# A fused image network on eight cores: the first attention's scores all computed ahead of its transposes, with the input loaded first

## The chip, the cores and the metric

The kernel runs on the 8 cores of one Trainium2 chip. Every core runs the same program on its own half of one of four images, and no core waits for another. A core has a matmul engine (TensorE, "PE" in the profile), a vector engine (VectorE, "DVE"), a scalar engine (ScalarE, "ACT"), a general engine (GpSimd, "POOL"), and SyncE ("SP"), which here only issues DMAs. Each engine works through its own list of instructions in order, and engines wait for each other by semaphores. The number that counts is the device time of the slowest core, in microseconds (us).

## The reference

Four blocks follow one another on an input of 4 images, 32 channels, 56 x 56 pixels. Only the first lines of the first block are touched by the change: an attention inside windows of 7 x 7 pixels.

```
def window_attention(x, wq, wk, wv, wo, go, bo):      # MID = 16, WIN = 7
    Qw = to_win(conv(xp, wq)); Kw = to_win(conv(xp, wk)); Vw = to_win(conv(xp, wv))
    attn = softmax(einsum('bci,bcj->bij', Qw, Kw) * SCALE, axis=-1)      # 49 x 49 per window
    ow = einsum('bij,bcj->bci', attn, Vw)
    return bn(conv(out, wo), go, bo, 1e-05)           # out: the windows put back in place
x = window_attention(x, wq, wk, wv, wo, go, bo) + x
t = softmax(conv(x, wt, pad=1), axis=1)               # 8 gates
x = silu(bn(conv(t, wp), gp, bp, 0.001)) + x
... # then depthwise and pointwise convolutions, three residual steps, a second
... # attention over 3 x 3 neighbours, and a last block with a table activation
```

## The kernel before

The whole network runs in one launch, with all weights in SBUF. Each core holds its half image as four parity planes of 28 x 28 points on 4 x 32 partitions. For the first attention the pixels are stored window by window (`x_windows`, tile `xwin`): 16 window positions in each of four bands ("quarters") of the image, 64 windows in all, 49 pixels each.

The work around the change, in the order of PE's list:

- Seven idle matmuls on zeros (L526), whose result nobody reads. Then the product of the key and query weights (L532), which needs the 10 KB `qk_weights`. DVE copies it to `qk_product` (L993, four copies).
- Two more idle matmuls, then the projection of the windows by that product (L520), in two halves (PSUM banks 0 and 1). Each half needs its half of `x_windows`. ACT (L1346) and DVE (L1000) copy the results to `kvz`, where ACT has already put the value weights (L1340, from `wv_quadrants`).
- Four groups of four window positions. `scores(i)` (L554) makes group i's scores and values in two PSUM banks: 4 and 5 for even groups, 6 and 7 for odd ones. DVE takes row maxima (L1016), subtracts them (L1020), sums the exponentials (L1007), inverts (L1029) and multiplies (L1031). ACT makes the exponentials (L1356) and copies the values out of PSUM (L1361, four copies, semaphore `s_v`).
- `turn_probs(i)` (L566) transposes the probabilities with the identity matrix. ACT copies them out (L1367, `t_ev`). `attend(g)` (L580) multiplies them with the values, and ACT copies that out (L1372, `pv_ev`).
- `project_out` (L601) applies `wo`. DVE adds the input (L1040), and then the gate's convolution starts with L630. From there on nothing is changed, so the start of L630 serves as the end of the stage.

A score group can be written only when the group two before it has been read out of the same banks. That is why `scores(2)` and `scores(3)` stand between the transposes:

```
if i >= 2:
    pe.wait_ge(S["s_sub"], i - 1)
    pe.wait_ge(S["s_v"], 4 * (i - 1))
```

On the DMA side SP issues `qk_weights`, the two halves of `x_windows`, `vectors`, two more copies of the input, and then ten packs of weights. ACT issues `wv_quadrants` and the identity. In the trace an f32 matmul appears as two records, so a group's four matmuls count as 8, and an entry such as "x16" of L554 is two groups.

Of the kernel before, what the change touches and what calls it, by code (L numbers as in the profile page):

```python
# [28 lines left out]
MID, WIN = CH // 2, 7  # L29
# [8 lines left out]
QUARTERS = 4  # L38
# [3 lines left out]
TOK = WIN * WIN  # L42
GROUPS = NWIN // 4
SLOTS = 2 * QUARTERS
KVW = TOK + MID
TALL = 64 + TOK
# [139 lines left out]
def program(nc, d):  # L186
    ctx = ExitStack()
    with ctx:
# [210 lines left out]
        def _(sp):  # L399

            sp.dma_start(qk_w[:, :], d["qk"]).then_inc(S["in_qk"], 16)
            half = NWIN // 2 * TOK
            sp.dma_start(xwin[:, 0:half], d["xw"][:, 0:half]).then_inc(S["in_xw0"], 16)
            sp.dma_start(xwin[:, half:2 * half], d["xw"][:, half:]).then_inc(S["in_xw1"], 16)
            sp.dma_start(V[:, :], d["vec"]).then_inc(S["in_vec"], 16)
            sp.dma_start(xp[:, :], d["xp"]).then_inc(S["in_xp"], 16)
            sp.dma_start(x_pairs, d["xq"]).then_inc(S["in_xp"], 16)
# [98 lines left out]
        def _(pe):  # L506
# [15 lines left out]
            def idle(n, bk):  # L522


                for _ in range(n):
# [7 lines left out]
                             ).then_inc(S["g_mm"], 1)  # L533
            idle(2, 3)
            pe.wait_ge(S["g_sb"], QUARTERS)
# [4 lines left out]
            def scores(i):  # L540

                pe.wait_ge(S["kv_act"], 2 * (i // 2 + 1))
                pe.wait_ge(S["kv_dve"], 2 * (i // 2 + 1))
                if i == 0:
                    pe.wait_ge(S["kv_v"], QUARTERS)
                if i == GROUPS - 1:
                    pe.wait_ge(S["zero_sx"], 3)
                if i >= 2:
                    pe.wait_ge(S["s_sub"], i - 1)
                    pe.wait_ge(S["s_v"], 4 * (i - 1))  # L550
                for k2 in range(2):
                    for h in range(2):
                        w = 4 * i + 2 * k2 + h
                        mm = nc.tensor.matmul(psum[64 * h:64 * h + 64, 4 + 2 * (i % 2) + k2, 0:QUARTERS * KVW]  # L554
                                              .rearrange("p (b c) -> p b c", b=QUARTERS),
                                              xwin[:, w * TOK:w * TOK + 64], kvz[:, :, w, :], start=True, stop=True,
                                              skip_group_check=True)
                mm.then_inc(S["s_mm"], 1)

            def turn_probs(g):  # L560
# [4 lines left out]
                for n in range(SLOTS // 2):  # L565
                    mm = nc.tensor.transpose(psum[:, g % 2, n * TALL:(n + 1) * TALL],  # L566
                                             sx[0:TALL, g, 2 * n:2 * n + 2, :].rearrange("p s t -> p (s t)"),
                                             ident[0:TALL, 0:TALL])
                mm.then_inc(S["t_mm"], 1)

            def attend(g):

                pe.wait_ge(S["t_ev"], g + 1)
                pe.wait_ge(S["s_v"], 4 * (g + 1))
                if g >= 1:
                    pe.wait_ge(S["pv_ev"], g)
                for k2 in range(2):
                    for h, pair in ((h, pair) for h in range(2) for pair in range(2)):
                        n, c0 = 2 * k2 + pair, (2 * k2 + h) * TOK
                        mm = nc.tensor.matmul(psum[64 * pair:64 * pair + 64, 2, c0:c0 + TOK],  # L580
                                              vb_sb[0:TALL, g, n, h, :], at_sb[0:TALL, g, n, 64 * h:64 * h + TOK],
                                              start=True, stop=True, skip_group_check=True)
                mm.then_inc(S["pv_mm"], 1)

            scores(0)
            scores(1)
            pe.wait_ge(S["in_ident"], 16)

# [3 lines left out]
            def project_out(h, y):  # L592

                pe.wait_ge(S["in_gate"], 16)
                pe.wait_ge(S["pv_ev"], GROUPS // 2 * (y + 1))
                for b in (2 * h, 2 * h + 1):
                    for j, (p, q) in enumerate(PAR):
# [8 lines left out]
            for i in range(GROUPS + 1):  # L606
                if i + 2 < GROUPS:
                    scores(i + 2)
                if i == 1:
                    attend(0)  # L610
                if i < GROUPS:
                    idle(TURN_IDLE[i], 3)
                    turn_probs(i)
# [367 lines left out]
        def _(dve):  # L981
# [28 lines left out]
            for i in range(GROUPS + 1):  # L1010
                if i < GROUPS:
                    bk = 4 + 2 * (i % 2)
                    sv = psum[0:TALL, bk:bk + 2, 0:4 * KVW].rearrange("p n (s c) -> p n s c", c=KVW)
# [306 lines left out]
        def _(act):  # L1320

            act.dma_start(wv_sb[:, :], d["wv4"]).then_inc(S["in_wv"], 16)
            act.dma_start(ident[:, :], d["ident"]).then_inc(S["in_ident"], 16)

# [27 lines left out]
            for i in range(GROUPS + 2):  # L1352
                if i < GROUPS:
                    act.wait_ge(S["s_sub"], i + 1)
                    t = sx[0:TALL, i, :, 0:TOK]
                    nc.scalar.activation(t, t, ACT.Exp, scale=MID ** -0.5).then_inc(S["s_exp"], 1)  # L1356
                    bk = 4 + 2 * (i % 2)
                    for h in range(2):
# [5 lines left out]
                if 1 <= i < GROUPS + 1:  # L1364
                    g = i - 1
                    act.wait_ge(S["t_mm"], g + 1)
                    nc.scalar.copy(at_sb[:, g].rearrange("p n t -> p (n t)"), psum[:, g % 2, 0:4 * TALL]  # L1367
                                   ).then_inc(S["t_ev"], 1)
                if i >= 2:
                    g2 = i - 2  # L1370
                    act.wait_ge(S["pv_mm"], g2 + 1)
                    nc.scalar.copy(owv[:, g2 // 2, 4 * (g2 % 2):4 * (g2 % 2) + 4],  # L1372
                                   psum[:, 2, 0:4 * TOK].rearrange("p (x r c) -> p x r c", x=4, r=WIN)
                                   ).then_inc(S["pv_ev"], 1)
# [366 lines left out]
```

## Time and profile before

| | us |
|---|---|
| median of 3 runs | 152.68 (152.58 to 152.85) |
| the profiled execution's own time | 153.29 |
| its span, on the slowest core (core 4) | 151.3 |
| spans of the 8 cores | 148.0 to 151.3 |
| busy on that core: PE, DVE, ACT, POOL | 129.2, 89.3, 71.3, 33.6 |
| start of L630 on cores 4, 3, 7 | 26.35, 25.14, 24.40 |

The profile shows one execution. The span runs from the first to the last instruction of a core, and the device time of the same execution is 2.0 us longer. The chain of waits follows the work back from the last instruction, each step to what released it. The timeline lists instructions in order of time; where several of a line follow one another they are merged, and a note in brackets gives the idle time of the engine before them and what ended it. The granted clock is 1.00 for 2.4 GHz and 0.50 for 1.2 GHz. It is printed as 1.00 from the start of the program, although the durations of the first matmuls show that the engine has not been raised yet.

### The profile page before, as it was taken

The page shows a single profiled execution, that of the slowest core. Times are in us where ns is not written, and L with a number is a line of the kernel's source. Part 1 is how long each engine was busy: PE and PEld are TensorE (multiplying, and loading weights), DVE is VectorE, ACT ScalarE, POOL GpSimd, SP SyncE. Part 2 cuts the span into 40 slices and gives each one's busy share as a digit, 9 for nine tenths or more (in the row PEclk, how much of TensorE's full clock was granted, in tenths as well). Part 3 has the DMA queues.
Part 4 walks back from the last instruction along what each step waited for, and adds up shares of the span by engine and source line. Part 5 has one row for each costly group of instructions (what it writes and reads, how often), then busy time and mean ns, then how long its engine had stood idle before and what let it go on. Part 6 is the DMA issues. An engine that isn't in the chain of part 4 may idle for free.

```text
span 151.3 us, 3346 instructions; the slowest of 8 cores (148.0 to 151.3 us)
## 1 busy us (share of the span) xinstructions
PE 129.2 (85%) x1393; PEld 68.0 (45%) x1393; DVE 89.3 (59%) x204; ACT 71.3 (47%) x143; POOL 33.6 (22%) x48
## 2 busy tenths in 40 slices
PE   7695988997968788999998779999898899687791
PEld 3232766666424343445437655333435475232250
DVE  6366853074934158695855542947565943796951
ACT  5427481054264559785755275712103605944400
POOL 8454340000000000000003401500582003960300
PEclk9997799999999999999999999999999999999999
DMA  4899900000000000000000000000000000155001
GB/s 88 224 281 294 342 19 4 4 4 2 2 0 4 0 0 0 0 0 0 4 0 4 0 0 4 0 0 0 4 0 0 2 4 0 57 99 113 4 0 53
DMA packets 4510, 6.13 MB, mean 41 GB/s; under 512 B 768, under 2 KB 3344, under 8 KB 4496
## 3 DMA queue, kind: packets, MB, share of 16 engines
q1 hardware_dynamic: 4208, 5.85, 13.8%
q8 instruction: 11, 0.18, 0.5%
q10 hardware_dynamic: 288, 0.07, 0.3%
q14 instruction: 3, 0.02, 0.1%
HBM read 5.52 MB, written 0.40 MB: 39 GB/s over the span
## 4 chain that ended last, share of the span: by engine, by line
PE 56%; DVE 22%; DMA 7%; ACT 6%; issue 3%; SPq 2%; POOL 1%; DVEq 0%; ACTq 0%
PE psum L692 21%; DVE reached L1262 4%; PE psum L514 4%; DMA x_windows<-xw 3%; PE psum L554 3%; DVE near_products L1196 3%; PE psum L897 3%; PE psum L520 2%; PE psum L757 2%; PE psum L630 2%; DMA weighted<-scratch 2%; DMA scratch<-argument 2%; PE psum L846 2%; SPq L420 2%; POOL weighted L483 1%
## 5 line engine op out<-in xcount | busy, mean ns | idle before, releaser
L692 PE MATMUL psum<-keys_and_wv_then_pairs,w_w 128*64 128x392 f32 (+4 forms) x144 | 25.6, 506 | 2.1 <-DVE keys_and_wv_then_pairs L1122 1.5
L692 PEld LDWEIGHTS psum<-keys_and_wv_then_pairs,w_w 128*64 128x64 f32 x144 | 11.6, 135 | 15.8 <-issue 12.9
L897 PE MATMUL psum<-reached,act_tables 128*32 128x392 f16 (+2 forms) x288 | 14.4, 308 | 3.7 <-DVE reached L1262 3.6
L459 POOL COPY map_c<-keys_and_wv_then_pairs 32x392 f32<-32x392 f32 (+1 forms) x8 | 3.0, 369 | 61.4 <-DVE keys_and_wv_then_pairs L1151 61.0
L526 PE MATMUL psum<-idle_zeros 128*128 128x256 bf16 x86 | 13.7, 292 | 1.0 <-DVE table_warmer L983 1.0
L692 PE MATMUL psum<-keys_and_wv_then_pairs,w_dw 128*64 128x336 f32 (+2 forms) x48 | 8.6, 506 | 2.9 <-DVE keys_and_wv_then_pairs L1115 1.8
L897 PEld LDWEIGHTS psum<-reached,act_tables 128*32 128x32 f16 x288 | 5.7, 95 | 10.3 <-DVE reached L1262 6.3
L526 PEld LDWEIGHTS psum<-idle_zeros 128*128 128x128 bf16 x86 | 7.5, 103 | 5.7 <-issue 3.5
L1501 ACT ACTIVATE argument<-psum,vectors 128x392 f16<-128x392 f32 (+2 forms) x6 | 3.0, 531 | 14.8 <-PE psum L867 8.5
L493 POOL TENSOR_SCALAR above_first_break<-argument 128x392 f16<-128x392 f16 (+2 forms) x6 | 7.0, 1186 | 12.7 <-ACT argument L1501 12.7
L1130 DVE TENSOR_SCALAR keys_and_wv_then_pairs<-psum,vectors 64x392 f32<-64x392 f32 (+5 forms) x15 | 8.2, 547 | 2.3 <-PE psum L692 2.1
L1425 ACT ACTIVATE keys_and_wv_then_pairs<-psum,vectors 64x392 f32<-64x392 f32 (+5 forms) x15 | 7.7, 516 | 3.4 <-PE psum L692 3.2
L1445 ACT ACTIVATE keys_and_wv_then_pairs<-psum 64x392 f32<-64x392 f32 (+5 forms) x15 | 6.5, 434 | 4.5 <-PE psum L692 4.3
L554 PE MATMUL psum<-keys_and_wv_then_pairs,x_windows 128*64 128x260 f32 x32 | 6.0, 520 | 2.0 <-DVE scores L1020 2.0
L1262 DVE TENSOR_SCALAR reached<-argument_copies,vectors 128x1568 f16<-128x1568 f16 (+2 forms) x12 | 7.0, 637 | 0.4
L1327 ACT ACT_TABLE_LOAD x5 | 6.4, 1283 | 1.7 <-PEq L1724 1.6
L692 PEld LDWEIGHTS psum<-keys_and_wv_then_pairs,w_dw 128*64 128x64 f32 x48 | 3.9, 135 | 7.3 <-issue 6.4
L1153 DVE TENSOR_SCALAR keys_and_wv_then_pairs<-psum 64x392 f32<-64x392 f32 (+3 forms) x10 | 5.0, 500 | 3.4 <-PE psum L692 3.3
L1521 ACT ACTIVATE reached<-argument_copies,vectors 128x1568 f16<-128x1568 f16 (+2 forms) x4 | 5.2, 1298 | 0.8 <-DVE argument_copies L1254 0.7
L1521 ACT ACTIVATE reached<-weighted,vectors 128x1568 f16<-128x1568 f16 x2 | 3.2, 1608 | 4.5 <-DMA weighted<-scratch 3.3
L846 PE MATMUL psum<-weighted,w_c 128*128 128x420 f32 x12 | 5.1, 533 | 0.2 <-POOL weighted L483 0.2
L554 PEld LDWEIGHTS psum<-keys_and_wv_then_pairs,x_windows 128*64 128x64 f32 x32 | 2.9, 187 | 5.2 <-issue 3.5
(195 smaller groups left out, 238.5 us busy)
## 6 DMA issues: line engine op xcount, KB each, us to landing
weighted<-scratch SPq DMA_DIRECT2D x8, 98.0 KB, 3.0
w_l<-pack_l SPq DMA_DIRECT2D x1, 576.0 KB, 9.6
w_dw<-pack_dw SPq DMA_DIRECT2D x2, 256.0 KB, 8.8
w_gate<-pack_gate SPq DMA_DIRECT2D x1, 464.0 KB, 7.9
x_windows<-xw SPq DMA_DIRECT2D x2, 196.0 KB, 4.3
x_parity<-xp SPq DMA_DIRECT2D x1, 392.0 KB, 5.4
near_products<-xq SPq DMA_DIRECT2D x1, 392.0 KB, 6.7
w_w<-pack_w SPq DMA_DIRECT2D x2, 192.0 KB, 8.9
```

Of the source, the lines that this page charges most:

```text
L493: nc.gpsimd.tensor_scalar(above[:, u, 0:n], xh[:, u, 0:n], BREAKS[0], None, ALU.is_ge).then_inc(S["above"], 1)
L526: nc.tensor.matmul(psum[:, bk, 0:IDLE], zeros[:, 0:128], zeros[:, :], start=True, stop=True)
L554: mm = nc.tensor.matmul(psum[64 * h:64 * h + 64, 4 + 2 * (i % 2) + k2, 0:QUARTERS * KVW] .rearrange("p (b c) -> p b c", b=QUARTERS), xwin[ ...
L692: mm = nc.tensor.matmul(psum[MAIN[h], bk, 0:n * SIDE], w[:, x, h, :], maps[h][:, span(h, first, n, entries), x:x + SIDE], start=(x == 0 an ...
L846: nc.tensor.matmul(psum[:, 6, 0:XW], W["v"], weighted[:, n, :], start=(n == V_ORDER[0]), stop=(n == V_ORDER[-1]), skip_group_check=True).t ...
L897: mm = nc.tensor.matmul(psum[32 * j:32 * j + 32, bk, 0:n], tab[:, coef, s, :], masks[:, u % 2, s, j, 0:n], start=(s == 0), stop=(coef == 0 ...
L1130: op = nc.vector.tensor_scalar(dst, src, bias, 0.0, ALU.add, ALU.max)
L1262: nc.vector.tensor_scalar(masks[:, u % 2, s, :, 0:n], argument_copies(u), vcol(f"t{s}"), None, ALU.is_ge).then_inc(S["mask_set"], 1)
L1327: nc.scalar.activation(warm[:, :], warm[:, :], func)
L1425: op = nc.scalar.activation(dst, src, ACT.Relu, bias=bias)
L1445: op = nc.scalar.activation(dst, src, ACT.Relu if step == STEPS - 1 else ACT.Identity, scale=1.0 / STEPS)
L1521: nc.scalar.activation(masks[:, u % 2, DVE_SETS, :, 0:n], argument_copies(u), ACT.Sign, bias=vcol(f"t{DVE_SETS}")).then_inc(S["sign_set"], 1)
```

## The change

All four calls of `scores` now come one after another, ahead of the first transpose. For that, group 2 gets banks 0 and 1 (which held the projection), and group 3 takes banks 4 and 5 again, after group 0 has been read. The transposes move to banks 2 and 3, the attended values to bank 6, and so `attend(0)` also waits until group 1 has been read from bank 6. Idle matmuls after the first transpose write bank 7 and not bank 3. Between the weight product and the projection there are seven idle matmuls and not two. SP issues the two halves of `x_windows` first and the identity after `vectors`; ACT issues `qk_weights` and then `wv_quadrants`.

```
+SCORE_BANKS = [4, 6, 0, 4]
+TURN_BANKS, ATTEND_BANK = [2, 3], 6
@@ SP
-            sp.dma_start(qk_w[:, :], d["qk"]).then_inc(S["in_qk"], 16)
             half = NWIN // 2 * TOK
             sp.dma_start(xwin[:, 0:half], d["xw"][:, 0:half]).then_inc(S["in_xw0"], 16)
             sp.dma_start(xwin[:, half:2 * half], d["xw"][:, half:]).then_inc(S["in_xw1"], 16)
             sp.dma_start(V[:, :], d["vec"]).then_inc(S["in_vec"], 16)
+            sp.dma_start(ident[:, :], d["ident"]).then_inc(S["in_ident"], 16)
@@ PE
-            idle(2, 3)
+            idle(7, 3)
             pe.wait_ge(S["g_sb"], QUARTERS)
@@ PE, scores(i)
-                if i >= 2:
-                    pe.wait_ge(S["s_sub"], i - 1)
-                    pe.wait_ge(S["s_v"], 4 * (i - 1))
+                if i == 3:
+                    pe.wait_ge(S["s_sub"], 1)
+                    pe.wait_ge(S["s_v"], 4)
@@ PE, attend(g)
-                pe.wait_ge(S["s_v"], 4 * (g + 1))
-                if g >= 1:
+                if g == 0:
+                    pe.wait_ge(S["s_v"], 8)
+                    pe.wait_ge(S["s_sub"], 2)
+                else:
+                    pe.wait_ge(S["s_v"], 4 * (g + 1))
                     pe.wait_ge(S["pv_ev"], g)
@@ PE
-            scores(0)
-            scores(1)
+            for i in range(GROUPS):
+                scores(i)
             pe.wait_ge(S["in_ident"], 16)
@@ PE, project_out
+                if y == 0:
+                    pe.wait_ge(S["s_sub"], GROUPS)
+                    pe.wait_ge(S["s_v"], 4 * GROUPS)
@@ PE
             for i in range(GROUPS + 1):
-                if i + 2 < GROUPS:
-                    scores(i + 2)
                 if i == 1:
                     attend(0)
                 if i < GROUPS:
-                    idle(TURN_IDLE[i], 3)
+                    idle(TURN_IDLE[i], 3 if i == 0 else 7)
                     turn_probs(i)
@@ ACT
+            act.dma_start(qk_w[:, :], d["qk"]).then_inc(S["in_qk"], 16)
             act.dma_start(wv_sb[:, :], d["wv4"]).then_inc(S["in_wv"], 16)
-            act.dma_start(ident[:, :], d["ident"]).then_inc(S["in_ident"], 16)
```

PE's list from the weight product to the second transpose, before. A row is a line of the program with what it writes and reads; `x_windows` and `keys_and_wv_then_pairs` make the scores, `probs_turned` and `values` the attended values:

```order
L532 MATMUL psum<-qk_weights 128x32
L526 MATMUL psum<-idle_zeros 128x256 x2
L520 MATMUL psum<-x_windows,qk_product 128x392 x2
L554 MATMUL psum<-keys_and_wv_then_pairs,x_windows 64x260 x12
L526 MATMUL psum<-idle_zeros 128x256 x2
L566 MATMUL psum<-ident_sb,scores 128x113 x4
L554 MATMUL psum<-keys_and_wv_then_pairs,x_windows 64x260 x4
L580 MATMUL psum<-probs_turned,values 64x49 x8
L526 MATMUL psum<-idle_zeros 128x256 x2
L566 MATMUL psum<-ident_sb,scores 128x113 x4
```

The same stretch of PE's list now (L534 is the weight product, L528 the idle matmuls, L556 the scores, L568 the transposes, L585 the attended values):

```order
L534 MATMUL psum<-qk_weights 128x32
L528 MATMUL psum<-idle_zeros 128x256 x7
L522 MATMUL psum<-x_windows,qk_product 128x392 x2
L556 MATMUL psum<-keys_and_wv_then_pairs,x_windows 64x260 x16
L528 MATMUL psum<-idle_zeros 128x256 x2
L568 MATMUL psum<-ident_sb,scores 128x113 x4
L585 MATMUL psum<-probs_turned,values 64x49 x8
L528 MATMUL psum<-idle_zeros 128x256 x2
L568 MATMUL psum<-ident_sb,scores 128x113 x4
```

The last four score matmuls stood behind the first transpose and now stand ahead of it; the idle matmuls ahead of the projection went from 2 to 7.

The head of SP's list of DMAs before:

```order
L401 DMA qk_weights<-qk 16x160
L403 DMA x_windows<-xw 128x392
L404 DMA x_windows<-xw 128x392
L405 DMA vectors<-vec 128x33
L406 DMA x_parity<-xp 128x784
```

And now:

```order
L404 DMA x_windows<-xw 128x392
L405 DMA x_windows<-xw 128x392
L406 DMA vectors<-vec 128x33
L407 DMA ident_sb<-ident 128x128
L408 DMA x_parity<-xp 128x784
```

The window halves and `vectors` moved up by one place, and everything from `x_parity` on keeps its place, because the identity came in where `qk_weights` went out.

## Rows read from the trace of the kernel before

**Rows 1.** All cores: span and mean granted clock.
```profile
core 3: 150.2 us, clock 1.000
core 4: 151.3 us, clock 0.989
...
core 7: 148.0 us, clock 1.000
```

**Rows 2.** Chain of waits, core 4, first 27 us: start, us, what.
```profile
0.72 0.36 SPq L401
...
1.14 0.41 SPq L403
...
1.61 5.04 DMA x_windows<-xw
...
10.24 0.58 DVE score_rows L1016
...
26.35 3.19 PE psum L630 x72
```

**Rows 3.** Timeline, core 4: start, us, engine, line; in brackets idle before and releaser.
```profile
1.04 1.68 PE L526 MATMUL psum<-idle_zeros 128*128 128x256 bf16 x7 [1.04 <-DVE table_warmer L983]
...
3.04 1.71 ACT L1340 COPY keys_and_wv_then_pairs<-wv_quadrants 32x256 f32<-32x256 f32 x4
...
3.21 0.61 PE L526 MATMUL psum<-idle_zeros 128*128 128x256 bf16 x2
...
4.80 1.65 PE L520 MATMUL psum<-x_windows,qk_product 128*128 128x392 f32 x2 [0.99 <-DMA x_windows<-xw]
...
6.69 1.68 PE L520 MATMUL psum<-x_windows,qk_product 128*128 128x392 f32 x2 [0.24 <-DMA x_windows<-xw]
...
8.29 2.78 PE L554 MATMUL psum<-keys_and_wv_then_pairs,x_windows 128*64 128x260 f32 x16
...
12.07 0.90 ACT L1361 COPY values<-psum 49x64 f32<-49x64 f32 x4
...
13.11 1.79 PE L554 MATMUL psum<-keys_and_wv_then_pairs,x_windows 128*64 128x260 f32 x8 [2.04 <-DVE scores L1020]
...
14.93 0.57 DVE L1016 TENSOR_REDUCE score_rows<-psum 113x8 f32<-113x392 f32 x1 [1.11 <-PE psum L554]
```

**Rows 4.** Line L520, late in the program, core 4: count, duration ns min/median/max, first and last start.
```profile
L520 PE MATMUL psum<-layer_out,w_l x4: 492/492/597, 127.4 to 128.5; 128*128 128x392 f32 x4
```

**Rows 5.** One stretch of core 4: busy time by engine, then granted clock, DMA share, GB/s.
```profile
14.00:15.00 1.00, 1.00 (x6) 0.18 (x3) 0.07 (x1) 0.56 (x3) 0.00 (x0) 0.50 1.04 335
```

**Rows 6.** Timeline, core 7, whose clock did not fall.
```profile
9.76 0.57 DVE L1016 TENSOR_REDUCE score_rows<-psum 113x8 f32<-113x392 f32 x1
...
12.63 1.10 PE L554 MATMUL psum<-keys_and_wv_then_pairs,x_windows 128*64 128x260 f32 x8 [2.03 <-DVE scores L1020]
...
13.76 0.56 DVE L1016 TENSOR_REDUCE score_rows<-psum 113x8 f32<-113x392 f32 x1 [0.42 <-PE psum L554]
...
14.48 0.54 ACT L1367 COPY probs_turned<-psum 128x452 f32<-128x452 f32 x1 [0.35 <-PE psum L566]
...
24.40 0.87 PE L630 MATMUL psum<-map_a,w_gate 128*32 128x196 f32 x16 [0.43 <-DVE map_a L1040]
```

**Rows 7.** Chain of waits, core 3, whose clock did not fall either.
```profile
10.49 0.58 DVE score_rows L1016
...
25.14 1.86 PE psum L630 x39
```

**Rows 8.** DMA issues, core 4: queue, count, KB each, us from issue to landing.
```profile
x_windows<-xw SPq DMA_DIRECT2D x2, 196.0 KB, 4.3
...
ident_sb<-ident ACTq DMA_DIRECT2D x1, 64.0 KB, 3.7
...
wv_quadrants<-wv ACTq DMA_DIRECT2D x1, 8.0 KB, 1.9
qk_weights<-qk SPq DMA_DIRECT2D x1, 10.0 KB, 1.7
```

More of the change, by code:

```diff
@@ L553, in scores @@
                         w = 4 * i + 2 * k2 + h
-                        mm = nc.tensor.matmul(psum[64 * h:64 * h + 64, 4 + 2 * (i % 2) + k2, 0:QUARTERS * KVW]
+                        mm = nc.tensor.matmul(psum[64 * h:64 * h + 64, SCORE_BANKS[i] + k2, 0:QUARTERS * KVW]
                                               .rearrange("p (b c) -> p b c", b=QUARTERS),
@@ L565, in turn_probs @@
                 for n in range(SLOTS // 2):
-                    mm = nc.tensor.transpose(psum[:, g % 2, n * TALL:(n + 1) * TALL],
+                    mm = nc.tensor.transpose(psum[:, TURN_BANKS[g % 2], n * TALL:(n + 1) * TALL],
                                              sx[0:TALL, g, 2 * n:2 * n + 2, :].rearrange("p s t -> p (s t)"),
@@ L579, in attend @@
                         n, c0 = 2 * k2 + pair, (2 * k2 + h) * TOK
-                        mm = nc.tensor.matmul(psum[64 * pair:64 * pair + 64, 2, c0:c0 + TOK],
+                        mm = nc.tensor.matmul(psum[64 * pair:64 * pair + 64, ATTEND_BANK, c0:c0 + TOK],
                                               vb_sb[0:TALL, g, n, h, :], at_sb[0:TALL, g, n, 64 * h:64 * h + TOK],
@@ L1011, in _ @@
                 if i < GROUPS:
-                    bk = 4 + 2 * (i % 2)
+                    bk = SCORE_BANKS[i]
                     sv = psum[0:TALL, bk:bk + 2, 0:4 * KVW].rearrange("p n (s c) -> p n s c", c=KVW)
@@ L1356, in _ @@
                     nc.scalar.activation(t, t, ACT.Exp, scale=MID ** -0.5).then_inc(S["s_exp"], 1)
-                    bk = 4 + 2 * (i % 2)
+                    bk = SCORE_BANKS[i]
                     for h in range(2):
@@ L1366, in _ @@
                     act.wait_ge(S["t_mm"], g + 1)
-                    nc.scalar.copy(at_sb[:, g].rearrange("p n t -> p (n t)"), psum[:, g % 2, 0:4 * TALL]
+                    nc.scalar.copy(at_sb[:, g].rearrange("p n t -> p (n t)"), psum[:, TURN_BANKS[g % 2], 0:4 * TALL]
                                    ).then_inc(S["t_ev"], 1)
@@ L1372, in _ @@
                     nc.scalar.copy(owv[:, g2 // 2, 4 * (g2 % 2):4 * (g2 % 2) + 4],
-                                   psum[:, 2, 0:4 * TOK].rearrange("p (x r c) -> p x r c", x=4, r=WIN)
+                                   psum[:, ATTEND_BANK, 0:4 * TOK].rearrange("p (x r c) -> p x r c", x=4, r=WIN)
                                    ).then_inc(S["pv_ev"], 1)
```

## The prediction

> **What bounds the kernel now.** I read the spans and clocks of all cores first, because the time is that of the slowest core. The cores run alike but end 3.3 us apart, and the slowest, core 4, has a mean clock of 0.989 where core 7, the fastest, has 1.000 [rows 1]. So before any chain there is the question of where the slow cores lose their 3 us.
>
> The chain of waits of core 4 answers where to look. From the start of L630 on the two cores need nearly the same: 151.3 - 26.35 = 124.95 us on core 4, 148.0 - 24.40 = 123.6 us on core 7, and 150.2 - 25.14 = 125.06 us on core 3, whose clock did not fall [rows 1, 2, 6, 7]. The change leaves that part alone. What it touches is the first 26 us.
>
> There the timeline shows three losses. (1) The second window half is issued at 1.61 and is there at 6.65, 5.04 us later [rows 2]; PE projects the halves from 4.80 and 6.69 and is done at 8.37 [rows 3]. (2) After the first two score groups PE stands still for 2.04 us, until 13.11 [rows 3]. The row names DVE as the releaser, but the code also waits there for `s_v`, and the last of ACT's four value copies ends at 12.07 + 0.90 = 12.97, just ahead of 13.11: it is ACT's copies that end this wait. After that pause the granted clock falls to its lower level of 1.2 GHz (0.50 in the stretch from 14 to 15 us) [rows 5], and the group takes 1.79 us where core 7, which stays at 2.4 GHz, needs 1.10 [rows 3, 6]. (3) DVE, which otherwise works through the groups without a pause, then waits 1.11 us for that group's scores; on core 7 it waits 0.42 us [rows 3, 6].
>
> What the fall costs in all is read by comparing cores: from the first row maximum to L630 core 4 takes 26.35 - 10.24 = 16.11 us, core 7 takes 24.40 - 9.76 = 14.64 and core 3 takes 25.14 - 10.49 = 14.65 [rows 2, 6, 7]. That is 1.47 us.
>
> **The change, part by part.**
>
> *Scores ahead (the fall of the clock).* `scores(2)` needs no bank that is in use, so its 1.10 us (at 2.4 GHz) come right behind `scores(1)`, inside the pause. `scores(3)` takes over the wait for `s_v` that `scores(2)` had. The pause is thus cut from about 2.0 to about 0.9 us, and behind it stand 1.10 us of scores, two idle matmuls and the transpose. Nothing is added to PE, only pulled forward. I take it that the clock then stays up: gain 1.47 us on core 4, nothing on core 3. Bounds: 0 (it falls all the same) and 1.47, in which the longer wait (3) of core 4 is already counted.
>
> *Scores ahead (DVE's wait).* `max(2)` now finds its scores ready when DVE comes. On core 7 that frees 0.42 us [rows 6]. Not all of it arrives: PE transposes group 0 no earlier than before, since `scores(3)` stands where `scores(2)` stood, so ACT's copy L1367 stays at 14.48 to 15.02 [rows 6], and ACT can't begin the exponentials of group 2 before that, however early DVE has subtracted their maxima. I take 0.3 us; bounds 0.1 and 0.47.
>
> *The window halves first.* Their issue moves up one place on SP, from 1.14 and 1.61 to 0.72 and 1.14, so 0.42 to 0.47 us [rows 2]. The second half would be there at 6.2. The five idle matmuls eat part of it: seven take 1.68 us [rows 3], so PE is free at 3.21 + 1.68 = 4.89 and not at 3.82. The first projection starts at 4.9 and not 4.80, ends at 6.55, and the second follows at once and not at 6.69. Gain on core 4 0.15 us; on a core whose first half comes late, such as core 3, up to 0.42.
>
> *The five idle matmuls (raising the clock).* The projection's two halves take 1.65 and 1.68 us, in two records each [rows 3]; near the end of the program such a record takes 492 ns, thus 0.98 us a half [rows 4]. So PE still works at its lower level here. It comes up only during the scores; the first two groups take 2.78 us where two at 2.4 GHz take 2 x 1.10 = 2.20 [rows 3, 6]. Now PE works from 1.04 us on with only the short wait for the weight product, and not with another from 3.82 to 4.80. So the clock should rise earlier. Bounds: 0 (no earlier), and 0.58 in the scores plus 3.33 - 4 x 0.492 = 1.36 in the projections, of which the second half's arrival at 6.2 leaves about 1.0 (6.2 + 0.98 = 7.2, where 8.2 stands by the term above). I take 0.4, near the low end, because before the change the high level came only during the scores, after 8.3, and a shift of PE's unbroken work from 4.8 to 3.2 need not bring it ahead of the projection.
>
> *`qk_weights` and `wv_quadrants` on ACT's queue.* This is the cost. `qk_weights` is still issued at 0.72, but now beside the first window half [rows 2]. Before, it was there 1.7 us after issue, and `wv_quadrants` after 1.9, with nothing large beside them; the identity, issued from ACT beside a window half, took 3.7 [rows 8]. For `qk_weights` the bounds are 0 and +2.0 us (3.7 - 1.7). All of a delay counts, because the weight product, its copy and the seven idle matmuls stand behind it. It has a sixth of the identity's bytes and is issued with the first descriptors of the program, so it is nearer to its own row; I take 0.1 us. `wv_quadrants` is issued at about 1.15 and may take 3.7 us, thus 4.85. ACT's four copies of it (1.71 us [rows 3]) then end at 6.6, and its copies of the first projected half, two at about half a us each, near 7.6, ahead of the second projection's end near 8.2: covered by 0.6 us. The identity, now issued fourth on SP, is needed at 14 us, nothing.
>
> A rule speaks against this part. The Trainium skill, "DMA: Bandwidth & Descriptors", section "Queues, rings and completion order", says that each DMA engine takes turns between the queues it has work for, and drains a whole packet of one before it goes to the next. By it moving a load to ACT's queue gives it no lane of its own; it may stand behind a whole packet of the window half. The 3.7 us of the identity beside the 1.9 us of `wv_quadrants` agree with the rule [rows 8]. By it I make the second rival below.
>
> *The other waits.* `attend(0)` waits for group 1's values, but ACT makes these before the copy L1367 that it waited for already; `project_out` waits for group 3's values, which ACT copies before the `pv_ev` it waited for. Nothing either way. POOL's memsets and the weight packs keep their places or move forward.
>
> **Sum.** Core 4: 1.47 + 0.3 + 0.15 + 0.4 - 0.1 = 2.2, so 149.1. Core 3: 0 + 0.3 + 0.42 + 0.4 - 0.1 = 1.0, so 149.2. The slowest core comes to 149.2, 2.1 us less than 151.3. The execution that was profiled took 153.29, so the same one would take 151.2; the median lies 0.61 below it at 152.68, which gives 150.6. I forecast **150.5 us**.
>
> **The rivals.**
>
> - *The clock rises before the projection.* Then up to 1.0 us more is gained there, on all cores; `wv_quadrants` would then bind near 7.6 and leave about 0.6 to 0.8. That gives 149.8 us. For it: PE is busy nearly without a break. Against it: seven idle matmuls and the weight product before 3.8 did not bring it up so far.
> - *`qk_weights` stands behind the first window half* (the rule above). A delay of 1.2 us, a little over the middle of its bounds, holds back everything and lets PE stand idle: 150.5 + 1.2 = 151.7. For it the identity's 3.7 us, against it the small size.
> - *The clock falls anyway*, on at least one of eight cores, for instance between the transposes, which are now spread thinner without scores among them. 150.5 + 1.47 = 152.0.
> - *Slower.* The second rival in full: `qk_weights` lands only with the whole window half, 4.3 us after issue [rows 8] and not 1.7. PE then stands idle until 5.0. From the old landing at 2.42 to the idle matmuls at 3.21 the product takes 0.8 us; with that, seven idle matmuls (1.68) and two projections (3.33) end at 10.8 and not 8.37 [rows 3]. Those 2.4 us are lost with 1.77 gained on core 4, and with just 0.3 gained on core 3: there 150.2 + 2.1 = 152.3 in span, 1.0 above the 151.3 of core 4, or 153.7 us. It decides from a delay of about 2 us on.
>
> **How the numbers follow.** Forecast 0.55; early clock 0.16; weights late by about 1 us 0.12; clock falls 0.07; nothing to be measured 0.05 (losses in the start eat the gains; a change of 0.2%, 0.3 us, is what a measurement can tell); slower 0.05. Faster by over 0.2% thus 0.90, where I round down to 0.88 for what I do not see, same 0.06, slower 0.06. The range reaches from the early clock (149.8, with 0.5 to spare) to the late weights (151.7 and 0.2): 149.3 to 151.9.
>
> **What would show it.** In the new profile: the clock 1.000 on all cores, and spans within about 1.5 us of each other (fall removed). From the first row maximum to L630 about 14.3 us on every core, and no DVE wait before the third maximum. The projection's halves below 1.6 us each, if the clock came earlier. `qk_weights` still 1.7 to 1.9 us to landing; 3 or more proves the second rival, and `wv_quadrants` above 5 shows ACT late. From L630 to the end 124 to 125 us as before; if that moved, the reasons above do not cover it.

## The result and the profile after

The changed kernel took 150.84 us (median of 4 runs, 150.63 to 151.42) beside 152.63 (152.41 to 152.85) for the kernel before: a ratio of 0.9887, with a 95% interval from 0.985 to 0.9924. Timed again later (E9 below) it took 151.25 beside 152.65, a ratio of 0.9919 (0.9887 to 0.9951). So it is faster by 1.1% in the first timing and 0.8% in the second. The forecast was 150.5 in a range of 149.3 to 151.9. A few executions in which half of the chip's cores ran long at a lower clock (the worst is one of E2, 165.64 us) are in the medians below, but not in the ratios, spans and counts.

The execution that was profiled took 150.82 us. The spans and clocks of all its cores, against [rows 1]:

```profile
core 0: 146.9 us, clock 1.000
core 1: 147.8 us, clock 1.000
core 2: 148.7 us, clock 1.000
core 3: 148.2 us, clock 0.998
core 4: 148.5 us, clock 1.000
core 5: 147.6 us, clock 1.000
core 6: 148.1 us, clock 1.000
core 7: 148.0 us, clock 0.999
```

The slowest span went from 151.3 to 148.7, the spans lie within 1.8 us of each other (foretold: about 1.5), and no core's clock fell in the first stage. Core 4, the one whose rows stand ahead of the prediction, reads as follows in the timeline (start, us, engine, line; in brackets idle before and releaser), against [rows 3]:

```profile
3.55 0.63 PE L534 MATMUL psum<-qk_weights 16*128 16x32 f32 x2 [0.83 <-DMA qk_weights<-qk]
4.11 1.67 PE L528 MATMUL psum<-idle_zeros 128*128 128x256 bf16 x7
...
5.41 1.71 ACT L1346 COPY keys_and_wv_then_pairs<-wv_quadrants 32x256 f32<-32x256 f32 x4 [2.29 <-DMA wv_quadrants<-wv]
5.58 2.82 PE L522 MATMUL psum<-x_windows,qk_product 128*128 128x392 f32 x4
...
8.48 2.85 PE L556 MATMUL psum<-keys_and_wv_then_pairs,x_windows 128*64 128x260 f32 x24
9.62 0.57 DVE L1022 TENSOR_REDUCE score_rows<-psum 113x8 f32<-113x392 f32 x1
...
12.49 1.10 PE L556 MATMUL psum<-keys_and_wv_then_pairs,x_windows 128*64 128x260 f32 x8 [1.15 <-ACT values L1367]
13.11 0.56 DVE L1022 TENSOR_REDUCE score_rows<-psum 113x8 f32<-113x392 f32 x1
...
23.98 2.35 PE L636 MATMUL psum<-map_a,w_gate 128*32 128x196 f32 x50 [0.43 <-DVE map_a L1046]
```

From the bottom up: the gate's first matmul (now L636) starts at 23.98 and not 26.35. From the first row maximum to it there are 23.98 - 9.62 = 14.36 us, where [rows 2] gave 16.11. The third row maximum at 13.11 has no bracket: DVE did not wait for it. PE's pause is 1.15 us and not 2.04, and now the row names ACT's value copies as its end. But the head of the stage is not as foretold. The weight product waits 0.83 us for its weights, and so the projection starts at 5.58, 0.8 us later than before, although its windows are there by then. Its four records take 2.82 us and all three score groups 2.85, or 0.95 each, against 2.78 for two: PE came to 2.4 GHz near the end of the projection (in E4 below four such records take 2.98). The loads of the same core, against [rows 8] (queue, count, KB each, us from issue to landing):

```profile
x_windows<-xw SPq DMA_DIRECT2D x2, 196.0 KB, 3.6
ident_sb<-ident SPq DMA_DIRECT2D x1, 64.0 KB, 4.4
qk_weights<-qk ACTq DMA_DIRECT2D x1, 10.0 KB, 2.8
wv_quadrants<-wv ACTq DMA_DIRECT2D x1, 8.0 KB, 4.2
```

The windows gained twice, by an earlier issue and by 0.7 us less on the way; both small loads on ACT's queue lost, 1.1 and 2.3 us, and the value weights are also issued 0.43 us later (at 1.15 us, behind the other load).

### The profile page after: what moved, and what is told of

Read it like the earlier page. It is cut to its first block, busy times and chain, and to the rows that moved or that the text cites. A ratio compares the mean times of both kernels' runs of the same rounds, so it can differ in the third digit from the quotient of the medians.

```text
span 148.7 us, 3357 instructions; the slowest of 8 cores (146.9 to 148.7 us)
## 1 busy us (share of the span) xinstructions
PE 128.0 (86%) x1398; PEld 68.5 (46%) x1398; DVE 89.2 (60%) x204; ACT 71.5 (48%) x143; POOL 33.6 (23%) x48
## 4 chain that ended last, share of the span: by engine, by line
PE 56%; DVE 24%; ACT 7%; issue 4%; DMA 4%; SPq 2%; POOL 1%; DVEq 0%; ACTq 0%
PE psum L698 22%; DVE reached L1268 4%; PE psum L516 4%; PE psum L522 3%; DVE near_products L1202 3%; PE psum L903 3%; PE psum L763 2%; DMA weighted<-scratch 2%; PE psum L636 2%; PE psum L528 2%; DMA qk_weights<-qk 2%; PE psum L852 2%; SPq L422 1%; POOL weighted L485 1%; DVE weighted L1238 1%
## 5 line engine op out<-in xcount | busy, mean ns | idle before, releaser
L528 PE MATMUL psum<-idle_zeros 128*128 128x256 bf16 x91 | 14.5, 296 | 1.0 <-DVE table_warmer L989 1.0
L528 PEld LDWEIGHTS psum<-idle_zeros 128*128 128x128 bf16 x91 | 8.3, 105 | 5.7 <-issue 3.1
L556 PE MATMUL psum<-keys_and_wv_then_pairs,x_windows 128*64 128x260 f32 x32 | 4.7, 441 | 1.2 <-ACT values L1367 1.1
L763 PE MATMUL psum<-keys_and_wv_then_pairs,w_c 128*32 128x112 f32 (+1 forms) x144 | 4.8, 285 | 0.4 <-DVE keys_and_wv_then_pairs L1157 0.4
```

The costliest lines, as they stand in the source:

```text
L528: nc.tensor.matmul(psum[:, bk, 0:IDLE], zeros[:, 0:128], zeros[:, :], start=True, stop=True)
L763: mm = nc.tensor.matmul(psum[32 * j:32 * j + 32, C1_BANKS[k], 0:nr * HALF], c1_w[:, x, h, 32 * (1 - p):32 * (1 - p) + 32], X[h][:, r:r + n ...
```

## The experiments

Each kernel was timed beside the kernel before on the same chip. Besides the time, four numbers of every run are used: the mean of the core spans over its executions, the share of core executions whose mean granted clock was below 0.995 ("fallen"; this counts a fall anywhere in the program, also the late ones of the last section), and from the profile the two parts of the stage, up to the first row maximum and from there to the gate's first matmul. The kernel before, timed with E1 to E4, had a mean span of 149.34 us and 44 of 136 core executions fallen.

| kernel | time, us | ratio to before (95%) | mean core span | fallen | first maximum, mean of 8 cores | from there to the gate |
|---|---|---|---|---|---|---|
| before | 152.63 | | 149.34 | 44 of 136 | 10.14 | 16.1 fallen, 14.65 not |
| changed | 150.84 | 0.9887 (0.985 to 0.9924) | 148.09 | 2 of 32 | 9.48 | 14.35 |
| E1 scores only | 151.22 | 0.9899 (0.9867 to 0.9931) | 148.47 | 0 of 32 | 10.06 | 14.35 |
| E2 pause filled | 152.24 | 0.9963 (0.9942 to 0.9984) | 149.07 | 2 of 72 | 10.09 | 14.65 |
| E3 loads only | 151.86 | 0.9938 (0.9913 to 0.9964) | 148.61 | 16 of 64 | 9.67 | 16.1 and 14.65 |
| E4 two idle matmuls | 151.05 | 0.9889 (0.9852 to 0.9925) | 148.14 | 0 of 32 | 9.46 | 14.35 |
| E5 weights first | 150.51 | 0.9860 (0.9815 to 0.9905) | 147.44 | 0 of 32 | 9.01 | 14.35 |
| E9 changed, again | 151.25 | 0.9919 (0.9887 to 0.9951) | 148.39 | 4 of 48 | 9.48 | 14.35 |
| E10 E5, again | 150.99 | 0.9901 (0.9869 to 0.9934) | 147.88 | 3 of 48 | 9.09 | 14.35 |
| E11 idle matmuls only | 152.74 | 1.0005 (0.9978 to 1.0033) | 149.12 | 47 of 88 | 9.45 | 16.1 and 14.65 |
| E12 all eight banks | 151.09 | 0.9901 (0.9869 to 0.9932) | 147.72 | 13 of 48 | 9.10 | 14.14 |

The last two columns come from one profiled execution of each kernel. The last is the value that most cores show to within 0.02 us (fallen cores 0.07); single cores lie up to 0.45 above it (core 0 of E10, 14.80), and the fallen core of E12 has 15.31.

### E1: the scores moved ahead, nothing else

Banks, order and waits as in the change; loads and the two idle matmuls as before:

```
+SCORE_BANKS = [4, 6, 0, 4]
+TURN_BANKS, ATTEND_BANK = [2, 3], 6
+            for i in range(GROUPS):
+                scores(i)
...
-                if i + 2 < GROUPS:
-                    scores(i + 2)
```

> The kernel before with only the scores moved ahead (banks, order, waits as in the change); loads and the two idle matmuls as before. Theory A (the gain is the clock that no longer falls, and DVE's shorter wait): granted clock 1.000 on all cores, from the first row maximum to the gate's first matmul 14.3 us instead of 16.1 on fallen cores, slowest span near 149.9, time 1.3 us less than before (151.3). Theory B (the gain is in the earlier loads and idle matmuls): time within 0.4 us of before.

151.22 us, 1.4 us less than before. No core fell in 32, and every core shows 14.35 but one at 14.51. Theory A, in its number as well, though the slowest span of the profiled execution was 149.0 and not 149.9. This one part holds most of the gain. In time nothing beyond it is shown: its ratio of 0.9899 lies between the two of the changed kernel, 0.9887 and 0.9919. What the loads and the idle matmuls add can be read only from the spans (148.47 here, 148.09 and 148.39 for the changed kernel) and from the first maximum (10.06 against 9.48).

### E2: PE's pause filled

```
             scores(0)
             scores(1)
+            idle(12, 3)
             pe.wait_ge(S["in_ident"], 16)
```

> The kernel before with 12 idle matmuls between the second and the third score group, and nothing else. They take about 1.3 us at 2.4 GHz and lie inside PE's pause of 2.0 us. Theory A: the clock falls on no core, which is worth 1.47 us on each of the cores where it fell; the slowest core is then one like core 3 of before, 150.2 in span, so 1.1 us less than before (151.5), and DVE's wait for the third group stays at 0.4 us. Theory B: no change.

The timeline of core 7:

```profile
8.58 3.04 PE L554 MATMUL psum<-keys_and_wv_then_pairs,x_windows 128*64 128x260 f32 x16
...
11.56 1.49 PE L526 MATMUL psum<-idle_zeros 128*128 128x256 bf16 x12
...
13.49 1.10 PE L554 MATMUL psum<-keys_and_wv_then_pairs,x_windows 128*64 128x260 f32 x8 [0.45 <-ACT values L1362]
```

The pause is 0.45 us and the third group takes 1.10 and not 1.79. All eight cores need 14.65 us from the first maximum to the gate; none needs 16.1. So matmuls on zeros in the pause keep the clock up, and the fall costs the 1.46 us that the comparison of cores gave. With the pause filled the wait for ACT is seen as it is: the bracket names `values`, L1362. Yet the time fell by only 0.4 us, not 1.1. The time is the slowest of eight cores, and in the runs of this kernel the slowest core, not fallen now, had a span of 150.1 on average, against 150.6 before: it is then another core, in the profiled execution core 7, whose projection started at 5.54 and whose first maximum came at 10.62, against 10.09 in the mean. What one core gains isn't what the chip gains.

### E3: the loads only

```
-            sp.dma_start(qk_w[:, :], d["qk"]) ...            # first on SP
+            sp.dma_start(ident[:, :], d["ident"]) ...        # fourth on SP
-            act.dma_start(ident[:, :], d["ident"]) ...
+            act.dma_start(qk_w[:, :], d["qk"]) ...           # first on ACT
```

> The kernel before with only the order of the loads changed. Theory A: the windows land one to two us earlier, the key and query weights 0.5 to 1.1 us later, so that the projection starts near 4.9 on every core, where it started between 4.3 and 5.9; the clock still falls on about half of the cores; 0.4 us less than before (152.2), because only the late cores gain. Theory B (the loads make the gain): 1 to 1.8 us less.

151.86, 0.8 us less, where theory A said 0.4 and B 1 to 1.8: the direction of A, twice its size. The projection starts at 4.57 to 4.97 on all cores (before: 4.33 to 5.93), and 16 of 64 core executions fell, against 44 of 136 (theory A had said about half). The timeline of core 2, which fell:

```profile
12.55 1.60 PE L554 MATMUL psum<-keys_and_wv_then_pairs,x_windows 128*64 128x260 f32 x8 [1.99 <-DVE scores L1020]
...
14.19 0.57 DVE L1016 TENSOR_REDUCE score_rows<-psum 113x8 f32<-113x392 f32 x1 [0.93 <-PE psum L554]
```

The pause of 1.99 us is there unchanged, and so is DVE's wait of 0.93 us. What the loads gain lies ahead of the first maximum, which comes at 9.67 and not 10.14 in the mean of the cores. On cores 3 and 7, where the value weights took 4.3 and 4.4 us, the first scores waited about 0.7 us for ACT's copies, and the first maximum came late, at 10.33 and 10.40.

### E4: the changed kernel with two idle matmuls

```
-            idle(7, 3)
+            idle(2, 3)
             pe.wait_ge(S["g_sb"], QUARTERS)
```

> The changed kernel with two idle matmuls ahead of the projection and not seven. Theory A: the projection starts when its weights are there, 0.4 us earlier (about 4.95 on a core like core 2 of the changed kernel); the clock rises later, in the scores, which costs up to 0.4 us at the first row maximum; together 0 to 0.3 us less than the changed kernel (150.6 to 150.8). Theory B (the five idle matmuls pay): 0.5 us or more above the changed kernel.

151.05 beside 150.84; mean span 148.14 beside 148.09; first maximum 9.46 beside 9.48. No difference. The projection starts at 4.6 to 5.0 and not 5.0 to 5.6 but then takes 3.0 us, at the lower clock throughout. What the five idle matmuls win in clock they lose in time. Neither theory hit its number (0 to 0.3 less; 0.5 more); the truth lies between.

### E5 and E10: the weights first again

SP issues the key and query weights first, then the two window halves, `vectors` and the identity; ACT issues only the value weights. Seven idle matmuls.

```
+            sp.dma_start(qk_w[:, :], d["qk"]) ...            # ahead of the windows
-            act.dma_start(qk_w[:, :], d["qk"]) ...
```

> The changed kernel, but SP issues the key and query weights first, then the two window halves, vectors and the identity; ACT issues only the value weights. So the identity still stands behind the windows, but the windows are issued as late as before the change. Theory A (the windows landed late before the change because the identity was loaded beside them, not because of their own place): they land 2.6 to 3.3 us after issue, the weights 1.6 to 1.8 after, the projection starts at 4.9 on every core (end of the seven idle matmuls), 0.1 to 0.7 us earlier than with the change: 150.5. Theory B (the place of the windows made it): they land 4 us and more after issue, the projection starts as in the kernel before, 4.3 to 5.9: 151.2, as with the scores alone.

150.51, the mean span 0.65 us below that of the changed kernel. The loads of core 4, and its projection:

```profile
x_windows<-xw SPq DMA_DIRECT2D x2, 196.0 KB, 3.5
...
wv_quadrants<-wv ACTq DMA_DIRECT2D x1, 8.0 KB, 2.2
qk_weights<-qk SPq DMA_DIRECT2D x1, 10.0 KB, 1.7
```

```profile
3.21 1.67 PE L529 MATMUL psum<-idle_zeros 128*128 128x256 bf16 x7
4.67 3.02 PE L523 MATMUL psum<-x_windows,qk_product 128*128 128x392 f32 x4
```

The weights are back at 1.7 us, and PE of this core works from 1.04 us on without a hole. On the windows theory B was nearer: over the eight cores they land 3.5 to 4.1 us after issue, as against 3.6 to 5.3 before and 2.6 to 3.6 with the change. In the means of the cores that is 3.85, 4.33 and 3.05 us: about 0.5 comes with the identity gone from beside them, and 0.8 with their place ahead of the weights. But that earliness was of little use to the changed kernel, which had to wait for its weights. The projection starts at 4.54 to 5.19, and the time is that of theory A, though its reason was the smaller part.

The comparison was repeated, both kernels on one chip:

> The kernel of e5 once more (weights first on SP, seven idle matmuls) beside the changed kernel. Theory A (the weights' delay of 0.5 to 1.1 us is what the new load order loses, and putting them first gives it back): 0.3 us less than the changed kernel, 150.5. Theory B (the difference of 0.3 us between the two was the chip's or the rounds'): within 0.15 us of it.

> The changed kernel once more, on the same chip as the next three, so that they can be compared without a change of chip. 150.8, as in its first timing (150.63 to 151.42).

E10 took 150.99 us and E9 151.25, 0.45 more than expected of it but inside the range of its first timing; mean spans 147.88 and 148.39. The first maximum is at 9.09 in the mean of E10's cores and 9.48 in E9's, as it was in E5 (9.01) and in the first profile of the changed kernel (9.48). The gain of 0.4 to 0.5 us there is thus seen twice. It is what the late small loads cost: not only the key and query weights, for E5 brings the value weights back to 1.7 to 2.2 us as well. The difference in time, 0.26 us, is near what theory A said (0.3), but the two ratios' intervals overlap, so the time alone does not prove it.

### E6, E7, E8: other ways to have both early

E6 puts the weights first on SP and the first window half first on ACT, both at 0.72. E7 is E6 with four idle matmuls, E8 is E5 with four.

```
+            sp.dma_start(qk_w[:, :], d["qk"]) ...
-            sp.dma_start(xwin[:, 0:half], d["xw"][:, 0:half]) ...
-            act.dma_start(qk_w[:, :], d["qk"]) ...
+            act.dma_start(xwin[:, 0:half], d["xw"][:, 0:half]) ...
```

> The changed kernel, but SP issues the key and query weights first and ACT the first window half, both at 0.72; then SP the second half and ACT the value weights. Theory A (in the changed kernel the weights wait behind the window half's packets because those came first on the DMA engines): now they are 0.03 us ahead of them and land after 1.7 to 2.0 us, not 2.2 to 2.8; projection at 4.9 to 5.1. 150.4. Theory B (two loads at one time always delay the small one, whichever queue it is on): 2.2 us and more as in the changed kernel, and the same time, 150.8.

> The same with four idle matmuls ahead of the projection and not seven, so that they end when the product is copied (near 4.3). Theory A: projection near 4.35, 0.5 us earlier; the clock rises at about the same time of the program as with seven, so the first row maximum gains 0.2 to 0.4: 150.2. Theory B (fewer idle matmuls let the clock rise later by as much): the same as with seven.

> The changed kernel with the loads in the order weights, windows, vectors, identity on SP, value weights on ACT, and four idle matmuls. Theory A: projection at 4.3 to 4.6 where the windows have landed by then; value weights after 1.9 us, so ACT's copies never bind: 150.2. Theory B (the late windows bind again): 150.8 to 151.2.

Times: 151.15, 151.18 and 151.23 us. None came near the 150.2 to 150.4 of its theory A. In E6 the loads of core 4 read:

```profile
x_windows<-xw ACTq DMA_DIRECT2D x1, 196.0 KB, 2.5
x_windows<-xw SPq DMA_DIRECT2D x1, 196.0 KB, 2.7
...
qk_weights<-qk SPq DMA_DIRECT2D x1, 10.0 KB, 2.1
```

Over the cores the weights take 2.0 to 2.6 us. That speaks against theory A of E6, which had them at 1.7 to 2.0 because their queue starts first. Issued together with a window half they were late on either of the two queues: 2.0 to 2.6 us here, 2.2 to 2.8 with the change. The changed kernel's delay therefore does not come from ACT's queue as such. E8, with four idle matmuls, starts its projection earlier than E5 (4.62 in the mean and not 4.81) and has its first maximum later, 9.81 against 9.01. So three idle matmuls more are worth 0.8 us there, and 0.7 us of time (150.51 beside 151.23; the second timing of E5's kernel, E10, had 150.99). In the changed kernel, where PE has waited 0.3 to 0.8 us for its weights just before, five more were worth nothing (E4). That this hole makes the difference is my reading; no run varies it alone. E7 gained nothing over E6: on cores 2 and 5, whose first maxima came last (10.13 and 10.47), PE waited 0.6 and 0.7 us for the copies of the projection, held up because ACT copies the value weights first and these landed 4.1 and 4.5 us after issue.

### E11: the idle matmuls alone

```
-            idle(2, 3)
+            idle(7, 3)
             pe.wait_ge(S["g_sb"], QUARTERS)
```

> The kernel before with seven idle matmuls ahead of the projection and not two, and nothing else. Theory A: the projection starts as before where the windows come late (4.9 and later), the clock rises one to two us earlier, the first row maximum comes 0.4 us earlier on average, the clock still falls in the pause on some cores: 0.3 us less than before. Theory B (the idle matmuls do nothing without the other parts): within 0.15 us of before.

152.74 beside 152.65: no change, with the interval around 1. It is theory B's number, but not because nothing happened. The first maximum comes at 9.45 in the mean, 0.7 us earlier, and 47 of 88 core executions fell, where beside it 32 of 128 of the kernel before did. Core 6 shows an early projection and both kinds of fall; PE's timeline, and two of its stretches (start and end, length, busy time of PE, PEld, DVE, ACT and POOL, then granted clock, DMA share and GB/s):

```profile
5.00 0.90 PE L520 MATMUL psum<-x_windows,qk_product 128*128 128x392 f32 x2
6.60 0.93 PE L520 MATMUL psum<-x_windows,qk_product 128*128 128x392 f32 x2 [0.70 <-DVE keys_and_wv_then_pairs L1000]
...
11.62 2.00 PE L554 MATMUL psum<-keys_and_wv_then_pairs,x_windows 128*64 128x260 f32 x8 [2.19 <-DVE scores L1020]
```

```profile
12.00:13.00 1.00, 1.00 (x8) 0.53 (x4) 0.65 (x1) 0.90 (x5) 1.00 (x3) 0.50 0.96 342
138.00:139.00 1.00, 0.94 (x12) 0.14 (x8) 0.69 (x2) 0.04 (x1) 0.00 (x0) 0.50 0.00 0
```

A half of the projection takes 0.90 us and not 1.65: PE is at 2.4 GHz from its start. Then it loses the clock in the untouched pause of 2.19 us. The second row shows a fall late in the program, taken up at the end. That the idle matmuls bring more falls in the pause is not shown: in the profiled execution four cores fell there (0, 2, 6 and 7), as many as in that of the kernel before (0, 2, 4 and 5), and the others fell late (1, and 0 and 6 a second time), which no core of the kernel before did. Two things work against the 0.7 us in this execution. The cores that fell late needed 125.66 to 125.91 us from the gate on, the others 124.10 to 124.87. And the gain in the mean is that of cores 0, 2 and 6; on cores 3 and 7 the first maximum still came at 10.48 and 10.25. How much of it the other executions lost by either stays open.

### E12: all eight banks

E5 with the fourth group in banks 2 and 3, so that no group waits for a read:

```
-SCORE_BANKS = [4, 6, 0, 4]
-TURN_BANKS, ATTEND_BANK = [2, 3], 6
+SCORE_BANKS = [4, 6, 0, 2]
+TURN_BANKS, ATTEND_BANK = [4, 5], 6
-                if i == 3:                      # in scores(i)
-                    pe.wait_ge(S["s_sub"], 1)
-                    pe.wait_ge(S["s_v"], 4)
```

The same two waits stand ahead of the first transpose instead.

> The kernel of e5 with the fourth score group in banks 2 and 3, so that no score group waits for a read; the transposes use banks 4 and 5 after group 0 is read from them. Theory A (the stage is now bound by DVE's chain of row operations): from the first row maximum to the gate's first matmul 14.2 and not 14.35, at most 0.15 us less than e5. Theory B (the fourth group's wait for ACT's value copies is what holds the stage): 13.9 or less, 0.4 us less.

14.13 to 14.15 us on five cores: theory A. On core 0 DVE works from the first maximum at 8.72 to 17.86 with one wait of 0.19 us shown, and then waits 3.77 us for the output projection, in the row below. So up to there the stage is DVE's own chain:

```profile
21.63 1.16 DVE L1047 SCALAR_TENSOR_TENSOR map_a<-psum,scaled_vectors,x_parity 128x392 f32<-128x392 f32 x2 [3.77 <-PE psum L607]
```

The time is that of E10 (151.09 and 150.99). 13 of 48 core executions fell, where 3 of 48 did in E10, which would account for the 0.2 us that the stage gained. Core 5 is one; its PE in the timeline, and two of its stretches, in the same columns as above:

```profile
12.95 0.60 PE L566 MATMUL psum<-ident_sb,scores 113*128 113x113 f32 x4 [0.77 <-DVE scores L1038]
14.18 1.10 PE L583 MATMUL psum<-probs_turned,values 113*64 113x49 f32 x16 [0.63 <-ACT probs_turned L1373]
```

```profile
12.00:13.00 1.00, 0.23 (x3) 0.05 (x1) 1.00 (x2) 0.93 (x4) 1.00 (x2) 1.00 0.99 309
...
15.00:16.00 1.00, 1.00 (x11) 0.85 (x10) 1.00 (x4) 0.62 (x3) 1.00 (x2) 0.50 1.01 315
```

With all scores in one piece PE has only 0.23 us of work between 12 and 13 us. The clock falls after 14 us, and the core needs 15.31 us and not 14.14. In the changed kernel the wait of the fourth group for ACT puts 1.10 us of scores into just that stretch, and in 80 core executions of it at most 6 fell.

## Why the prediction came out as it did, point by point

- *The fall of the clock, 1.47 us on a fallen core.* Right: 16.11 became 14.36 on core 4, of which E2 gives 1.46 to the clock alone. Nearly no core fell any more (6 of 80 in the two timings, and none in this stage in either profile). The rival that it falls elsewhere anyway had a possible place right, as E12 shows, but did not take hold here.
- *DVE's wait, 0.3 us.* Right: 14.65 became 14.35, in E1 and in the changed kernel. The pause came out at 1.15 us where I said about 0.9, with no effect.
- *The window halves first, 0.15 us on core 4, up to 0.42 on a late core.* Too small: the windows came 0.42 us earlier by their issue and, in the mean of the cores, 1.3 us by their way (4.33 to 3.05). In E3, where the late weights are counted in, the projection starts 0.5 us earlier in the mean (4.69 and not 5.18), and the first maximum comes 0.47 us earlier; from E1 to E4 it comes 0.60 earlier.
- *The weights on ACT's queue, "I take 0.1 us".* This is the step that failed. The weights landed 2.2 to 2.8 us after issue over the cores, and not 1.7, a delay of 0.5 to 1.1. I had put them near their own row for their small size; they behaved like the other row, that of the identity. "All of a delay counts" was off by a little too. Before, the weights were there at 2.42 and the product began at 2.65, without waiting for them. In the changed kernel it began 0.6 us later in the mean of the cores and 0.9 later on core 4, where I had 0.1. The second rival, with 1.2, thus came true in about half its size. The rule that stood beside it, from the Trainium skill ("DMA: Bandwidth & Descriptors", section "Queues, rings and completion order"), that a DMA engine drains a whole packet of one queue before it turns to the next, had spoken for a wait. The measured delay and E6, where the change of queue left 2.0 to 2.6 us, agree with it; that turns are taken packet by packet no run here shows.
- *The five idle matmuls, 0.4 us.* Not borne out. The clock did come earlier: on core 4 the first two groups took 2.78 us, and three now take 2.85. But the idle matmuls push the projection back by as much: with two of them, in E4, the first maximum comes at 9.46 us in the mean, with seven at 9.48. As such they bring nothing in this kernel. What was gained ahead of the first maximum came from the loads, the late weights notwithstanding.
- *The cover of the value weights, 0.6 us.* Too thin. They took 2.8 to 4.2 us, where I had allowed 3.7, and on core 6, where the projection was also done early (7.28 us, at a clock that rose inside it), PE waited for ACT's copies; the row below, from the timeline of core 6 of the changed kernel, is the first three score groups:

```profile
8.07 2.85 PE L556 MATMUL psum<-keys_and_wv_then_pairs,x_windows 128*64 128x260 f32 x24 [0.79 <-ACT keys_and_wv_then_pairs L1352]
```

- *The sum.* Ahead of the first maximum I had 0.45 us for core 4 (0.15 + 0.4 - 0.1); it was 10.24 - 9.62 = 0.62, made of a loss of 0.8 at the projection's start and a gain of 1.4 behind it. The total was near partly by luck: two errors in the same place had opposite signs. The slowest span was foretold at 149.2 and was 148.7, the median at 150.5 and was 150.84.
- *The rest of the program.* 124 to 125 us foretold, 123.5 to 124.5 measured; on core 4 it took 0.43 us less than before, a part of that core's 2.8 that the change does not explain. The prediction called 124.95, 123.6 and 125.06 us nearly the same, but they differ by as much as the fall costs: of the 3.3 us between cores 4 and 7 the fall is 1.47, this untouched part 1.35, and the start 0.48. Over all profiles here it lies between 123.4 and 125.9 us on single cores. That spread of 2.5 us is larger than the whole effect of 1.8, and I did not settle it beyond the late falls of the clock.

## What to carry to other kernels

Compare the cores of one execution before explaining a chain: where equal programs end 3 us apart, the difference is already measured, and here the clock was 1.47 us of it, nearly half. Compare the part that the change leaves alone with the same care. Work that is ready belongs into the pauses of the matmul engine, but spread so that no pause grows elsewhere: filling the pause kept the clock up (E1, E2), more work ahead of it gave nothing in time (E11), and with all scores at once 13 of 48 core executions fell (E12). A small load on which everything waits is better issued alone ahead of the large ones than beside them on another queue: that brought the first maximum 0.4 to 0.5 us forward (E5, E10), though the time alone does not prove it.

## What the runs showed of the hardware beyond that

Between 3 and 5 us the loads of the input are much slower than just after, and not evenly so. GB/s by stretch (the last column; the one before is the DMA share), core 2 of the changed kernel:

```profile
2.00:3.00 1.00, 0.71 (x4) 0.17 (x2) 0.83 (x2) 0.99 (x2) 1.00 (x3) 1.00 0.83 277
3.00:4.00 1.00, 0.69 (x3) 0.62 (x4) 0.31 (x1) 0.13 (x1) 1.00 (x3) 1.00 1.22 187
4.00:5.00 1.00, 1.00 (x6) 0.69 (x5) 0.75 (x4) 0.32 (x1) 0.82 (x1) 1.00 0.36 96
5.00:6.00 1.00, 1.00 (x5) 0.62 (x4) 0.00 (x0) 0.93 (x4) 0.83 (x5) 1.00 1.11 321
```

and core 4 of E5:

```profile
4.00:5.00 1.00, 1.00 (x6) 0.84 (x4) 0.20 (x2) 0.60 (x2) 0.81 (x1) 1.00 0.13 49
5.00:6.00 1.00, 1.00 (x2) 0.01 (x1) 0.00 (x0) 0.00 (x0) 0.00 (x0) 1.00 1.18 341
```

On these two cores little moves between 4 and 5 us, with loads queued; core 6 of E5 has its trough between 3 and 4 us (24 GB/s). Windows that are issued 0.42 us earlier have less of their way in it; that would fit their gain of more than their issue, but is not shown. What makes the trough stays open: no run took it away.

And the clock can fall a second time, after 137 us, in the last block, where PE waits for DVE. In E10 it happened on core 6:

```profile
136.06 0.35 PE L904 MATMUL psum<-reached,act_tables 128*32 128x392 f16 x4 [1.25 <-DVE reached L1269]
```

```profile
137.50:140.50 3.00, 3.00 (x30) 0.80 (x26) 2.53 (x5) 1.60 (x1) 1.32 (x1) 0.50 0.02 5
```

That core needed 125.53 us from the gate's first matmul on, the others of the same execution 123.70 to 124.90. It occurred on one core each of E6, E7, E8 and E10 and on three of E11, and two core executions of the changed kernel have a mean clock of 0.989, in its slowest run of 151.42 us.

The pause ahead of it is that of a late load. DVE, for which PE waits in the row above, waits itself for a load of 98 KB into `weighted`:

```profile
135.38 1.70 DVE L1269 TENSOR_SCALAR reached<-weighted,vectors 128x1568 f16<-128x1568 f16 x3 [1.61 <-DMA weighted<-scratch]
```

On core 4 of the changed kernel, whose clock stayed up, DVE waits 0.88 us there and PE 0.52. Between 128 and 142 us PE waits 1.0 us or more at once on 11 of the 112 cores profiled here; on all 11 DVE has waited 1.37 to 1.82 us for this load just before. 7 of these fell, and none of the other 101. So each late fall went with such a wait, but not each such wait with a fall (core 3 of E9 waited 1.38 us and stayed up). The kernel before has the same last block, without such a wait in its profile. Why the load comes later on some cores stays open, and a cure there was not tried.
